# Linear layer and scores of a two-layer graph network: three matmuls of 256 columns for each operand instead of two of 384

## The edit

For each stationary operand of `ht` there are three matmuls of 256 columns: the first 256 columns of the linear layer; then its last 128 together with the first 128 of the scores; then the last 256 of the scores. For the middle one, `wt` and `g` are put side by side in one SBUF tensor with rows of 1280 elements, and its moving operand is a pattern of two runs of 128 elements (`third_columns`); it writes the upper half of the `proj[j]` bank. The three are issued as 9 + 9 + 9: `linear(j)` now has the first 256 columns alone, and `scores(j)` holds the middle nine and the last nine. `proj` and `score` of one j lie in two neighbouring banks of one PSUM tensor, so that the 384 scores can be read as one row across both. The `proj` bank is thus in use until `masked` has been read from it, and the next slot's `project(c)` waits for that too.

VectorE: `add_bias(1)` comes after `mask_scores(0)`; `measure(before)` comes after `split_g(2)`; `split_h` comes after `out_scalars` and before `mask_scores(0)`. ScalarE: `take_hl(1)` comes after `finish(before)` and `exponent(0)`.

```diff
-    FURTHER = (2, 0, 0)
+    FURTHER = (0, 2)
+    ROW = L * H + 2 * S
...
-        wt = placed("wt", 0, (L, NH * H), (NH, H), (H, 1))
-        g = placed("g", LINE // 4, (NH, 2 * S), (2 * S, 1))
+        wt_g = {part: sb(f"wt_g_{part}", [P, NH * ROW + S + LINE], F32R)[:, 3 * LINE // 4:3 * LINE // 4 + NH * ROW + S]
+                for part in ("hi", "lo")}
+        wt_g_rows = {part: flat[:, 0:NH * ROW].rearrange("p (k r) -> p k r", k=NH) for part, flat in wt_g.items()}
+        wt = {part: rows[:, :, 0:L * H].rearrange("p k (l h) -> p l k h", l=L) for part, rows in wt_g_rows.items()}
+        g = {part: rows[:, :, L * H:ROW] for part, rows in wt_g_rows.items()}
...
-        proj = [bank(f"proj{c}", [P, 2 * S]) for c in range(NH)]
-        score = [bank(f"score{j}", [P, 2 * S]) for j in range(NS)]
+        both = bank("both", [P, NS, 4 * S])
+        proj = [both[:, c, 0:2 * S] for c in range(NS)] + [bank("proj2", [P, 2 * S])]
+        score = [both[:, j, 2 * S:3 * S] for j in range(NS)]
+        score_row = [both[:, j, 3 * P:3 * P + SCORES] for j in range(NS)]
...
                 if c < NS:
                     pe.wait_ge(hl_full_ready, s.done(NS, c + 1 - NS))
+                    pe.wait_ge(masked_ready, s.done(NS, c + 1 - NS))
...
-                            wide = S + FURTHER[c]
+                            wide = S + FURTHER[s.layer] if c == 0 else S
...
             def linear(s, i):
...
-                        last = nc.tensor.matmul(proj[i][:, 0:H], ht[a][:, s.half, k, i * P:(i + 1) * P],
-                                                wt[b][:, s.layer, k, :],
+                        nc.tensor.matmul(proj[i][:, 0:S], ht[a][:, s.half, k, i * P:(i + 1) * P],
+                                         wt[b][:, s.layer, k, 0:S],
+                                         start=(k == 0 and a == b), stop=(k == NH - 1 and b == "lo"))
+
+            def third_columns(s, part, k, j):
+
+                at = k * ROW + s.layer * H + S
+                step = k * ROW + L * H + j * P - at
+                return wt_g[part][:, at:at + 2 * step].rearrange("p (n r) -> p n r", n=2)[:, :, 0:P]
+
+            def scores(s, j):
+
+                pe.wait_ge(g_lo_ready, s.done(NH, NH))
+                for k in range(NH):
+                    for a, b in PASSES:
+                        last = nc.tensor.matmul(proj[j][:, S:2 * S].rearrange("p (n r) -> p n r", n=2),
+                                                ht[a][:, s.half, k, j * P:(j + 1) * P], third_columns(s, b, k, j),
                                                 start=(k == 0 and a == b), stop=(k == NH - 1 and b == "lo"))
                 last.then_inc(hl_done, 1)
-
-            def scores(s, j):
-                if j == 0:
-                    pe.wait_ge(g_lo_ready, s.done(NH, NH))
-                pe.wait_ge(masked_ready, s.done(NS, j + 1 - NS))
                 for k in range(NH):
                     for a, b in PASSES:
-                        last = nc.tensor.matmul(score[j][:, 0:SCORES], ht[a][:, s.half, k, j * P:(j + 1) * P],
-                                                g[b][:, k, j * P:j * P + SCORES],
+                        last = nc.tensor.matmul(score[j], ht[a][:, s.half, k, j * P:(j + 1) * P],
+                                                g[b][:, k, (j + 1) * P:(j + 3) * P],
                                                 start=(k == 0 and a == b), stop=(k == NH - 1 and b == "lo"))
                 last.then_inc(score_done, 1)
```

More of the change, by code:

```diff
@@ L159, in build @@
         unused = sb("unused", [P, H])
-        proj = [bank(f"proj{c}", [P, 2 * S]) for c in range(NH)]
-        score = [bank(f"score{j}", [P, 2 * S]) for j in range(NS)]
+        both = bank("both", [P, NS, 4 * S])
+        proj = [both[:, c, 0:2 * S] for c in range(NS)] + [bank("proj2", [P, 2 * S])]
+        score = [both[:, j, 2 * S:3 * S] for j in range(NS)]
+        score_row = [both[:, j, 3 * P:3 * P + SCORES] for j in range(NS)]
         ctx_ps = bank("ctx_ps", [P, NS, 2 * S])
         spare = bank("spare", [P, 2 * S])
-        first_bank = [score[0][:, 0:S], score[1][:, 0:S], ctx_ps[:, 0, 0:S]]
+        first_bank = [score[0], score[1], ctx_ps[:, 0, 0:S]]
         lin_bank = [[spare[:, 0:H], ctx_ps[:, 0, 0:H], ctx_ps[:, 1, 0:H]], [spare[:, 0:H]] * NH]
@@ L505, in slot @@
                     transpose_lin(1, (s.phase - 1,))
[L506 to L511, removed]
+                linear(s, 1)
+                scores(s, 0)
                 scores(s, 1)
@@ L696, in slot @@
                 take_hl(s, 0)
-                take_hl(s, 1)
                 if outputs(before):
@@ L700, in slot @@
                 exponent(s, 0)
+                take_hl(s, 1)
             def first():
@@ L790, in mask_scores @@
                 dve.wait_ge(exp_ready, s.done(NS, j + 1 - NS))
-                nc.vector.tensor_tensor(masked[:, j, :], score[j][:, 0:SCORES], mask[:, s.stream, j, :],
+                nc.vector.tensor_tensor(masked[:, j, :], score_row[j], mask[:, s.stream, j, :],
                                         ALU.mult).then_inc(masked_ready, 1)
@@ L912, in last_slot @@
                 mask_scores(s, 0)
-                add_residual_late(prev, 1)
-                weigh_block(s, 0)
                 add_bias(s, 1)
-                split_p_block(s, 0)
             def slot(s):
@@ L941, in slot @@
                     split_w(1, s.phase - 1)
-                if outputs(before):
-                    measure(before)
                 split_g(s, 2)
@@ L947, in slot @@
                 if outputs(before):
+                    measure(before)
                     out_variance(before)
@@ L955, in slot @@
                 add_bias(s, 0)
-                if exists(nxt) and not outputs(before):
-                    split_h(nxt)
-                add_bias(s, 1)
                 if outputs(before):
                     out_scalars(before)
-                if exists(nxt) and outputs(before):
-                    split_h(nxt)
+                split_h(nxt)
                 mask_scores(s, 0)
+                add_bias(s, 1)
             def first():
@@ L978, in last @@
                 mask_scores(LAST, 1)
-                weigh_block(LAST, 1)
-                split_p_block(LAST, 1)
+                weigh(LAST)
+                add_residual_late(LAST.shift(-1), 1)
                 out_variance_summed(before)
```

## What the kernel has to compute

```python
for l in range(2):
    m_left  = einsum('bsh,oh->bso', h, W_left[l])
    m_right = einsum('bsh,oh->bso', h, W_right[l])
    u_left  = einsum('bih,bjh->bij', h, m_left) / sqrt(384)
    u_right = einsum('bih,bjh->bij', h, m_right) / sqrt(384)
    u = u_left * triu(adj) + u_right * swapaxes(triu(adj, 1), 1, 2)
    e = exp(u) * adj
    attention = e / (sum(e, axis=2) + 1e-10)
    h_lin = einsum('bsh,oh->bso', h, W_lin[l]) + b_lin[l]
    h = relu(layer_norm(attention @ h_lin, ln_a[l], ln_b[l]))
out = layernorm(x + h)
```

## Baseline

| | |
|---|---|
| median of 3 runs | 953.43 us (953.27 to 953.63) |
| profiled execution, its own time | 953.65 us |
| its span | 951.9 us |
| TensorE matmul busy | 938.0 us (99%), 6577 matmuls |
| VectorE busy | 794.0 us (83%) |
| ScalarE busy | 522.5 us (55%) |
| GpSimd busy | 393.4 us (41%) |
| granted TensorE clock, mean | 0.996 of full speed |

### Profiler output for the unedited kernel

The page is one execution under the profiler, slowest core; times in us unless marked ns, Lnnn a source line. Parts: engine busy times, 40 slices in busy tenths (PEclk is TensorE's granted clock), DMA queues, the critical chain, the costliest instruction groups (busy, mean ns, idle before and its releaser), DMA issues.

```text
span 951.9 us, 18866 instructions
## 1 busy us (share of the span) xinstructions
PE 938.0 (99%) x6577; PEld 936.0 (98%) x6577; DVE 794.0 (83%) x1877; ACT 522.5 (55%) x1089; POOL 393.4 (41%) x423
## 2 busy tenths in 40 slices
PE   9999999999999999999999999999999999999994
PEld 9999999999999999999999999999999999999994
DVE  5887998779987799868998789977899778997787
ACT  4555654555545555465555565554655555554564
POOL 2223464235632355323563245522555315652252
PEclk9999999999999999999999999999999999999998
DMA  8753344233451334522444324533255332562101
GB/s 177 195 116 73 73 102 127 50 73 73 106 138 47 62 77 110 131 55 52 101 106 111 68 40 106 144 68 67 40 112 148 75 66 49 110 146 69 36 19 50
DMA packets 305454, 84.86 MB, mean 89 GB/s; under 512 B 268240, under 2 KB 305360, under 8 KB 305360
## 3 DMA queue, kind: packets, MB, share of 16 engines
q1 hardware_dynamic: 304016, 82.87, 38.6%
q10 hardware_dynamic: 1344, 0.79, 0.3%
HBM read 58.46 MB, written 25.17 MB: 88 GB/s over the span
## 4 chain that ended last, share of the span: by engine, by line
PE 98%; issue 1%; DVE 1%; POOL 0%; ACT 0%; POOLq 0%; DVEq 0%; ACTq 0%
PE proj L442 41%; PE score L464 21%; PE proj L453 21%; PE ctx_ps L484 14%; PE spare L517 0%; PE ctx_ps L491 0%; PE spare L407 0%; POOL out_inv L1010 0%; DVE stats L822 0%; POOL zy L1034 0%; POOL hl_lo L1015 0%; PE score L521 0%; DVE zy L896 0%; DVE zy L833 0%; POOLq L85 0%
## 5 line engine op out<-in xcount | busy, mean ns | idle before, releaser
L593 ACT CAST g_hi<-proj 128x512 fp32r<-128x512 f32 x192 | 112.6, 587 | 162.2 <-PE proj L442 162.2
L1015 POOL TENSOR_TENSOR hl_lo<-hl_full,hl_hi 128x384 fp32r<-128x384 f32 x127 | 152.5, 1214 | 100.4 <-ACT hl_hi L598 100.4
L442 PE MATMUL proj<-ht_hi,wr_hi 128*128 128x256 f32 (+1 forms) x576 | 160.0, 278 | 0.0
L442 PE MATMUL proj<-ht_hi,wr_lo 128*128 128x256 f32 x576 | 159.5, 277 | 0.0
L442 PE MATMUL proj<-ht_lo,wr_hi 128*128 128x256 f32 x576 | 159.4, 277 | 0.0
L442 PE MATMUL proj<-ht_lo,wl_hi 128*128 128x256 f32 x576 | 158.9, 276 | 0.0
L442 PE MATMUL proj<-ht_hi,wl_hi 128*128 128x256 f32 x576 | 158.7, 276 | 0.0
L442 PE MATMUL proj<-ht_hi,wl_lo 128*128 128x256 f32 x576 | 158.7, 276 | 0.0
L776 DVE TENSOR_TENSOR g_lo<-proj,g_hi 128x512 fp32r<-128x512 f32 x192 | 129.8, 676 | 18.1 <-ACT g_hi L593 14.6
L464 PE MATMUL score<-g_lo,ht_hi 128*128 128x384 f32 x384 | 129.3, 337 | 0.0
L464 PE MATMUL score<-g_hi,ht_hi 128*128 128x384 f32 x384 | 129.1, 336 | 0.0
(11 more groups left out here) (110 smaller groups left out, 2357.6 us busy)
## 6 DMA issues: line engine op xcount, KB each, us to landing
x_res<-in_x SPq DMA_DIRECT2D x32, 384.0 KB, 3.7
z_rows<-zy SPq DMA_DIRECT2D x32, 384.0 KB, 2.4
tiles<-z_rows SPq DMA_DIRECT2D x128, 96.0 KB, 3.0
tiles<-in_x SPq DMA_DIRECT2D x124, 96.0 KB, 3.2
out<-zy SPq DMA_DIRECT2D x31, 384.0 KB, 2.6
adj_tiles<-in_adj SPq DMA_DIRECT2D x128, 64.0 KB, 2.6
adj_stage<-in_adj SPq DMA_DIRECT2D x32, 256.0 KB, 3.1
w_stage<-in_L_gnn_W_lin SPq DMA_DIRECT2D x2, 576.0 KB, 6.0
```

Of the source, the lines that this page charges most:

```text
L442: last = nc.tensor.matmul(proj[c][:, at:at + wide], w[a][:, s.layer, k, c, :], turned(ht[b], s)[:, k * S:k * S + wide], start=(step == 0), ...
L593: nc.scalar.copy(g["hi"][:, c, :], proj[c][:, :]).then_inc(g_hi_ready, 1)
L1015: nc.gpsimd.tensor_tensor(hl["lo"][:, i, 0:H], hl_full[:, i, :], hl["hi"][:, i, 0:H].bitcast(F32), ALU.subtract).then_inc(hl_lo_ready, 1)
```

## Forecast, written ahead of the run

The prediction took TensorE to bound the kernel everywhere, so distances between matmul starts count. Saving 0.0077 us on each of 1152 operands made 8.8 us less, with few waits expected: 944.8 us, range 941 to 955.

## On the chip

Slower: a run takes 2.3% more time than it did.

The kernel became slower: median 975.87 us (975.41 to 976.27) against 953.53 us (953.27 to 953.85) in the same session, a ratio of 1.0234 with a 95% interval of 1.0222 to 1.0246, or 22.3 us more. The profiled execution has a span of 973.7 us against 951.9.

A forecast was written before the change was run, and what follows sets the result against it.

The forecast's parts named there:

- TensorE bounds the kernel, and the distance between starts is what counts.: Whole kernel: the chain that ended last is 98% TensorE and hardly waits, so the distance between matmul starts counts.
- 256 columns cost 0.113 us, so that three of 256 are 0.339 us against 0.3467 for two of 384.: Linear layer and scores: 0.0077 us less for each of 1152 operands, 8.8 us in all, all on the path.
- ten steps: Ten 256-column matmuls just before the linear layer, 493.33 to 494.46: 1.13 us, 0.113 us each.
- New waits cost a microsecond or two.: Scores and next slot's first projection: few waits expected; slots with late ScalarE may cost a microsecond or two in all.
- The two places that it named: Scores needing g_lo(2) after 2.03 us, next slot's first projection needing masked(0); both to hold with half a microsecond to spare.
- The strongest rival, that the two-run operand costs TensorE extra at its break.: 1152 middle matmuls: 0.020 us more each, 23 us added, 8.8 gained, about 968 us; slower by over 0.2%: chance 0.19.

## Review

### Why the prediction was wrong

The prediction was 944.8 us, 8.8 less than before, with a range of 941 to 955; the kernel took 975.87 us, 22.3 more. The main cause has two parts. The pace of the 256-column matmuls made it 18.3 us slower than forecast: 14.5 in the linear layer and scores (5.7 lost instead of 8.8 gained) and 3.8 in the projections. New waits of TensorE made it 12.5 us slower, where the text allowed one or two and the sum that gave 944.8 held none. Together these are 30.8 of the 31.1 us between forecast and measurement.

**TensorE bounds the kernel, and the distance between starts is what counts.** Right as a way of counting: pace and waits, both taken from the distances between matmul starts, account for 22.0 of the 22.3 us. That TensorE hardly waits held for the kernel before, whose last-ending chain was TensorE for 98%; in the changed kernel it was 86%.

**256 columns cost 0.113 us, so that three of 256 are 0.339 us against 0.3467 for two of 384.** This is the step that failed. It took the pace of the projections for a property of 256 columns. It is not: a stream of them ran at 0.1135 or at 0.118 us, and at 0.120 with the moving operands at another place in SBUF. In the changed kernel the linear layer and scores ran at 0.1173 us on average. Three are 0.352 us, 0.005 more than the old pair (0.347) instead of 0.008 less, which is 5.7 us more over the kernel instead of 8.8 less. The 0.113 us of the kernel before rested on a detail. With its one matmul of 258 columns in each slot set back to 256, that kernel took 961.96 us instead of 953.53, its projections 0 and 1 at 0.118 us. And with two more columns at both borders, the changed kernel got 0.1142 us in linear layer and scores and 13.9 us of matmul time back. Even at that pace three of 256 are 0.3426 us, and the gain would be 5.0 us and not 8.8; the 0.113 came from ten steps. The diff changed just these things (which matmul has the two extra columns, and the place of wt and g), and the prediction passed over both.

The Trainium skill, in "TensorE: Matmul & The Clock Gate", section "Back-to-back issue gap", gives 262 cycles as the isolated gap of one warm matmul of 256 columns, which is 109 ns at 2.4 GHz. By it three would be 0.3275 us, an estimate from that page. This case's traces differ: 113.5, 118 and 120 ns in kernels with a mean granted clock of 0.994 to 0.997, so the clock does not tell the three paces apart, and the measurement decides.

**New waits cost a microsecond or two.** This step failed too: it was 12.5 us. The two places that it named did get waits: the scores, for g_lo(2) (the lo part of the third projection), and the next slot's first projection, for masked(0). A third, the context, which waits for pt_lo, it did not name. The margins were read in one slot of the kernel before, where g_lo(2) was to come 1.3 us after the start of the linear layer, 0.7 us before it is needed. In the same slot of the changed kernel it came after 2.12 us, 0.1 too late, as VectorE reached it later than before. Where ScalarE still had the next slot's h and the mask to do, g_lo(2) came 0.3 us late. In the third of the four slots in a row in which VectorE also measures an output norm, masked(0) came 0.15 us late instead of half a microsecond early. The first slots and the last were not looked at. In the last, 5.2 us are lost where the kernel before lost about 2: both blocks are now weighed behind the second mask, TensorE stands still for 3.0 us until pt_lo comes, and the matmuls behind that ran at a granted clock of 0.57. With less work for VectorE and the mask copy put later, the changed kernel took 969.48 us, 6.4 less, about what its waits fell by (14.6 to 8.2 us). The waits also explain why mending the pace helps so little: with the two extra columns alone it took 971.29 us, since 9.2 of the 13.9 us came back as waits.

**The strongest rival, that the two-run operand costs TensorE extra at its break.** The slowdown came, but by another mechanism, so that this forecast of about 968 us had its direction right by luck. With the middle operand read in one run of 256 the kernel took 974.76 us, 1.1 less, and the pace stayed at 0.1171 against 0.1173.

**What stays open.** What picks the pace was not found: it changed with the address of the moving operands, with the columns issued before, and behind waits of TensorE, in either direction. That equal offsets of the two sets of moving operands give the fast pace is refuted: with wt and g moved to the offset of `ht`, the kernel took 981.09 us. With the two extra columns and less work for VectorE and ScalarE together the kernel still took 963.73 us, 10 more than before, with 16.8 us of waits, 6.5 of them behind GpSimd's out_inv. So no run showed the forecast gain; that it would appear without any waits (963.73 less the 13.5 us of waits beyond those of the kernel before is about 950) is worked out and not measured.

### What to carry to other kernels

Take the cost of a matmul from the distance between starts, but not from one place: look at how far the distance of one shape varies within the trace, and treat a difference of 4% as a pace that may change with layout and neighbours before you multiply it by thousands. An odd constant that widens a matmul by two columns may be there for such a reason; undo it in the old kernel first and measure. And where the bottleneck engine never waits, find its smallest lead over the others in each kind of slot, first and last slots too, before speeding it up or giving it a new semaphore: here 9.2 of the 13.9 us that the two extra columns gave back went into waits at once.

### What the runs showed of the hardware

- A stream of fp32r matmuls of 256 columns with a weight load each ran at 0.1135, 0.118 or 0.120 us from start to start at nearly the same granted clock (means of 0.994 to 0.997); the printed durations stay at 0.28 us throughout. Streams of 384 columns stayed at 0.173 to 0.174 us in both kernels in which they occur.
- Two more columns in one matmul of each slot moved the run of 36 matmuls that it opens from 0.118 to 0.114 us: 8.4 us in all when they were taken out of the kernel before.
- The paces change at the border between operands of different tensors, sometimes a few matmuls behind it, and behind a wait of TensorE. A wait does not always change it, and it can do so either way: in the changed kernel the scores behind a wait ran at 0.113 us in 8 of 14 slots and at 0.118 in 6, and projection 2 fell from 0.114 to 0.118 in six slots behind a wait in the context.
- Starting the SBUF tensor of the moving operands 48 elements earlier turned 0.118 into 0.120 us and cost 5.2 us.
- After TensorE had stood still for 3.0 us in the last slot, the granted clock was 0.57 of full speed over the next 4 us and matmuls of 386 columns came at 0.32 us instead of 0.18. In the kernel before (1.7 us still) and in the one with both extra columns and less work (3.1 us still) it stayed at 1.00.
